# Softplus summed wholly in PSUM, and a third of the products delta times u moved from GpSimd to VectorE

**Profiler page.** One profiled execution on the slowest core, in us unless ns is written; L12 is line 12 of the kernel. 1 busy time (PEld: TensorE's weight loads), 2 busy tenths in 40 slices (PEclk: granted clock), 3 DMA queues, 4 the chain that ended last, 5 costly groups with the idle time before them and its releaser, 6 DMA issues. The chain is left out here.

```text
span 2845.4 us, 43437 instructions; the slowest of 8 cores (2802.2 to 2845.4 us)
## 1 busy us (share of the span) xinstructions
PE 2350.4 (83%) x13642; PEld 1702.7 (60%) x13642; DVE 2601.3 (91%) x2471; ACT 2341.3 (82%) x3908; POOL 2303.0 (81%) x909
## 2 busy tenths in 40 slices
PE   4988888898888888888888888887887678887599
PEld 1746666676666666666666666666665554443498
DVE  5969999999999999999999999999999977699843
ACT  3449999999999999999999999999999865477621
POOL 2349999999999999999999999999999944442310
PEclk9989999888999999999999999999999989798588
DMA  3431112111111111211112121111111259446730
GB/s 85 127 105 43 57 47 63 42 61 49 50 56 49 61 56 42 64 42 61 56 47 63 38 61 49 50 60 39 53 48 38 71 125 213 142 176 217 230 98 9
DMA packets 78970, 216.56 MB, mean 76 GB/s; under 512 B 12428, under 2 KB 17430, under 8 KB 78135
## 3 DMA queue, kind: packets, MB, share of 16 engines
q1 hardware_dynamic: 74548, 200.35, 23.3%
q0 software_dynamic: 3392, 12.98, 1.5%
q10 hardware_dynamic: 804, 0.46, 0.1%
HBM read 137.04 MB, written 76.71 MB: 75 GB/s over the span
## 5 line engine op out<-in xcount | busy, mean ns | idle before, releaser
L1337 DVE TENSOR_TENSOR_SCAN arena<-banks,carry,arena 128x512 f32<-128x512 f32 x1728 | 2046.8, 1263 | 18.5 <-ACT banks L1014 16.7
L804 POOL TENSOR_TENSOR arena<-arena 128x1536 f32<-128x1536 f32 x576 | 1972.5, 3482 | 0.2 <-issue 0.2
L1701 PE MATMUL banks<-cst,arena 128*128 128x128 f32 x10512 | 1361.4, 279 | 346.9 <-DVE arena L1337 171.2
L1701 PEld LDWEIGHTS banks<-cst,arena 128*128 128x128 f32 x10512 | 1179.0, 143 | 763.7 <-DVE arena L1337 575.6
L1014 ACT ACTIVATE banks<-arena,aneg 128x512 f32<-128x512 f32 x1728 | 1195.8, 692 | 106.4 <-DVE arena L1337 103.1
L1024 ACT ACTIVATE arena<-banks,cct 128x384 f32<-128x384 f32 x1152 | 651.2, 565 | 12.3 <-PE banks L1701 11.4
L1696 PE MATMUL banks<-arena,cst 128*128 128x512 f32 x612 | 319.1, 604 | 0.7 <-ACT arena L964 0.7
L783 POOL TENSOR_TENSOR arena<-arena 128x1024 f32<-128x1024 f32 x54 | 129.3, 2394 | 37.0 <-DVE arena L1299 37.0
L1434 DVE TENSOR_TENSOR_SCAN arena<-arena 128x768 f32<-128x768 f32 x66 | 118.2, 1814 | 4.7 <-DMA h_d<-arena 2.5
L1873 PE MATMUL banks<-y_hi,w 128*128 128x384 f32 x384 | 113.6, 374 | 0.0
L1617 PE MATMUL banks<-arena,wdl 97*128 97x512 f32 x216 | 112.9, 607 | 0.6 <-ACT cct L960 0.3
(11 more groups left out here) (158 smaller groups left out, 1954.4 us busy)
## 6 DMA issues: line engine op xcount, KB each, us to landing
arena<-bc_d SPq DMA_DIRECT2D x144, 512.0 KB, 3.8
h_d<-arena SPq DMA_DIRECT2D x96, 384.0 KB, 2.4
arena<-u_d SPq DMA_DIRECT2D x36, 256.0 KB, 4.0
z_d<-arena SPq DMA_DIRECT2D x18, 256.0 KB, 2.1
u_d<-arena SPq DMA_DIRECT2D x4, 1152.0 KB, 6.0
arena<-u_d SPq DMA_DIRECT2D x36, 128.0 KB, 4.2
yf_d<-arena SPq DMA_DIRECT2D x18, 256.0 KB, 4.3
yb_d<-arena SPq DMA_DIRECT2D x18, 256.0 KB, 4.3
```

Of the source, the lines that this page charges most:

```text
L804: pool.tensor_tensor(dbu[:, g % DBU_RING, ks, :], du[:, c % 2, ks, :], b, ALU.mult).then_inc(dBu_ready, 1)
L1337: dve.tensor_tensor_scan(h[:, g % H_RING, k, :], DA[k % 2][:, :], dbu[:, g % DBU_RING, k, :], carry[:, n, k:k + 1], ALU.mult, ALU.add).the ...
L1701: return pe.matmul(to, of, ident, start=first, stop=True, is_transpose=True, skip_group_check=True)
```

**Starting point.**

| | before |
|---|---|
| time, median of 3 runs | 2826.16 us (2823.26 to 2858.22) |
| the profiled execution's own time | 2847.2 us |
| its span on the slowest core | 2845.4 us |
| VectorE busy | 2601.3 us (91%) |
| TensorE matmul busy | 2350.4 us (83%) |
| ScalarE busy | 2341.3 us (82%) |
| GpSimd busy | 2303.0 us (81%) |
| scans on VectorE | 1728, 1263 ns each |

**Reference program.**

```python
delta = softplus(dt_r @ W_delta + b_delta)        # 768 channels x 9216 steps
def step(h, inps):                                # for each of N = 16 states n
    dA = exp(dt[:, :, None] * A)
    h = dA * h + (dt * u_t)[:, :, None] * B_t[:, None, :]
    y = einsum('bdn,bn->bd', h, C_t) + Dv * u_t
```

**Change tried.** For every delta tile of chunks 1 to 17, the constant 1 (negative, then positive) is added to the bank by matmuls with a row of ones, and 1 + e is formed in the bank itself by matmuls with minus the identity; ScalarE takes the log from the bank. The bank is then rebuilt by adding 1, e, the log, |x/2| and delta's matmul once more, and ScalarE copies it to dt. VectorE's addition is gone; VectorE multiplies tiles 0 and 1 by u, straight from the bank, and GpSimd keeps tiles 2 to 5. Chunk 0 is finished ahead of the scan as before.

```diff
+LN_SLOT, COPY_SLOT, DU_SLOT = 4, 3, 4
...
-                if (made := piece(step, DU_AT)) and made[1] % 2:
+                if (made := piece(step, DU_AT)) and made[1] in (3, 5):
                     times_u(made[0], made[1] // 2)
...
-            def minus_one_plus_exp(m, i):
-                act.wait_ge(exp_neg_done, KT * m + i + 1)
-                act.activation(ww[:, i % 2, :], ee[:, i % 2, :], ACT.Copy, bias=-1.0, scale=-1.0).then_inc(one_plus_exp, 1)
-
             def log_of_sum(m, i):
-                act.wait_ge(one_plus_exp, KT * m + i + 1)
+                act.wait_ge(sum_negated, KT * (m - 1) + i + 1)
+                act.activation(ll[:, i % 2, :], delta_bank(m, i)[:, :], ACT.Ln, scale=-1.0).then_inc(ln_done, 1)
+
+            def copy_softplus(m, i):
+                act.wait_ge(softplus_added, KT * (m - 1) + i + 1)
+                wait(act, decay_ready, KT * N * (m - 1))
+                wait(act, du_first, 2 * (m - 1))
+                wait(act, du_rest, 4 * (m - 1))
+                act.copy(dt[:, m % 2, i, :], delta_bank(m, i)[:, :]).then_inc(dt_ready, 1)
...
                     if is_state(g - 1):
                         scale_block(g - 1, k - 2)
+                    if k == COPY_SLOT and (made := piece(g, FINISH_AT)):
+                        copy_softplus(*made)
+                    if k == LN_SLOT and (made := piece(g, LOG_AT)):
+                        log_of_sum(*made)
...
-                if made := piece(g, LOG_AT):
-                    minus_one_plus_exp(*made)
...
-                if made := piece(g, LOG_AT):
-                    log_of_sum(*made)
...
-            def finish_softplus(m, i):
-                item = KT * m + i
-                dve.wait_ge(one_plus_exp, item + 1)
-                dve.wait_ge(softplus_added, 3 * (item + 1 - KT))
-                wait(dve, decay_ready, KT * N * (m - 1))
-                wait(dve, du_ready, KT * (m - 1))
-                dve.scalar_tensor_tensor(dt[:, m % 2, i, :], ww[:, i % 2, :], 1.0, delta_bank(m, i)[:, :], ALU.add, ALU.add) \
-                    .then_inc(dt_ready, 1)
+            def times_u(m, i):
+                dve.wait_ge(dt_ready, KT * m + i + 1)
+                wait(dve, dBu_ready, 2 * N * (m - 1))
+                dve.tensor_tensor(du[:, m % 2, i, :], delta_bank(m, i)[:, :], uu[m % 2][:, 0, :], ALU.mult).then_inc(du_first, 1)
...
-                    if k == 3 and (made := piece(g, FINISH_AT)):
-                        finish_softplus(*made)
+                    if k == DU_SLOT and (made := piece(g, FINISH_AT)) and made[1] < 2:
+                        times_u(*made)
...
             def delta(m, i):
...
                     pe.wait_ge(dt_ready, KT * m + i)
+                    pe.wait_ge(du_first, 2 * m + min(i, 2))
...
-            def add_to_delta(m, i, made, part):
-                pe.wait_ge(made, KT * m + i + 1)
-                pe.matmul(delta_bank(m, i)[:, :], ident, part[:, i % 2, :], start=False, stop=True, skip_group_check=True) \
-                    .then_inc(softplus_added, 1)
+            def unit(to, at, first):
+                pe.matmul(to, one_row, units[0:1, at:at + 1].broadcast_to([1, T]), start=first, stop=True, skip_group_check=True)
+
+            def add_tile(to, matrix, part):
+                return pe.matmul(to, matrix, part, start=False, stop=True, skip_group_check=True)
+
+            def negate_sum(m, i):
+                pe.wait_ge(exp_neg_done, KT * m + i + 1)
+                unit(delta_bank(m, i), 128, True)
+                add_tile(delta_bank(m, i), minus_ident[:, :], ee[:, i % 2, :]).then_inc(sum_negated, 1)
+
+            def add_correction(m, i):
+                pe.wait_ge(ln_done, KT * m + i + 1)
+                unit(delta_bank(m, i), 0, False)
+                add_tile(delta_bank(m, i), ident, ee[:, i % 2, :])
+                add_tile(delta_bank(m, i), ident, ll[:, i % 2, :])
+
+            def add_positive_part(m, i):
+                add_tile(delta_bank(m, i), ident, ab[:, i % 2, :])
+                add_tile(delta_bank(m, i), wdl[:, i * 128:(i + 1) * 128], xd[0:97, :]).then_inc(softplus_added, 1)
...
                     if is_state(g - 1):
                         turn_h(g - 1, b)
...
-                    if b == 2 and (made := piece(g, FINISH_AT)):
-                        add_to_delta(*made, ln_done, ll)
-                    if b == 3 and (made := piece(g, LOG_AT)):
-                        add_to_delta(*made, abs_done, ab)
+                    if b == 0 and (made := piece(g, FINISH_AT)):
+                        add_positive_part(*made)
+                    if b == 1 and (made := piece(g, LOG_AT)):
+                        negate_sum(*made)
...
                 if made := piece(g, LOG_AT):
-                    add_to_delta(*made, exp_neg_done, ee)
+                    add_correction(*made)
                 if is_state(g) and g % N in D_STEPS:
                     add_skip(g // N, D_STEPS.index(g % N))
```

More of the change, by code:

```diff
@@ L171, in vmamba_then_s6 @@
         f_yw = sb("f_yw", [128, 2, LAT])
-        one_row = sb("one_row", [1, 128])
+        units = ctx.enter_context(nc.sbuf_tensor("units", [1, 130], F32R))
+        one_row = units[0:1, 0:128]
+        minus_ident = sb("minus_ident", [128, 128])
         picked_thirds = ctx.enter_context(nc.sbuf_tensor("picked_thirds", [128, 2 * NDIR * PIECES], mybir.dt.uint32))
@@ L368, in vmamba_then_s6 @@
         ln_done = sem("ln_done")
+        sum_negated = sem("sum_negated")
         softplus_added = sem("softplus_added")
         dt_ready = sem("dt_ready")
-        du_ready = sem("du_ready")
+        du_first = sem("du_first")
+        du_rest = sem("du_rest")
         B_spread = [sem(f"B_spread_{q}") for q in range(2)]
@@ L604, in load_u @@
             def load_u(m):
-                wait(sp, du_ready, KT * (m - 1))
+                wait(sp, du_first, 2 * (m - 1))
+                wait(sp, du_rest, 4 * (m - 1))
                 wait(sp, xdbl_psum, m - 1)
@@ L682, in load_sums @@
                     sp.wait_ge(d_added, 2 * (NCH - 1))
-                    sp.wait_ge(du_ready, KT * (NCH - 1))
+                    sp.wait_ge(du_first, 2 * (NCH - 1))
+                    sp.wait_ge(du_rest, 4 * (NCH - 1))
                     sp.wait_ge(xdbl_psum, NCH - 1)
                 if u == 1:
-                    sp.wait_ge(du_ready, KT * NCH)
+                    sp.wait_ge(du_first, 2 * NCH)
+                    sp.wait_ge(du_rest, 4 * NCH)
                     sp.wait_ge(xdbl_psum, NCH)
@@ L764, in _ @@
         def _(pool):
-            pool.memset(one_row[:, :], 1.0).then_inc(row_set, 1)
+            pool.memset(units[0:1, 0:128].bitcast(F32), 1.0)
+            pool.memset(units[0:1, 128:130].bitcast(F32), -1.0).then_inc(row_set, 1)
             pool.memset(p_xp, 0.0).then_inc(pads_zeroed, 1)
@@ L782, in times_u @@
                 wait(pool, dBu_ready, 2 * N * (m - 1))
-                pool.tensor_tensor(du[:, m % 2, ks, :], dt[:, m % 2, ks, :], u_of(m, pair), ALU.mult).then_inc(du_ready, 2)
+                pool.tensor_tensor(du[:, m % 2, ks, :], dt[:, m % 2, ks, :], u_of(m, pair), ALU.mult) \
+                    .then_inc(du_rest if pair else du_first, 2)
             def keep_carry(g):
@@ L800, in state @@
                     ks = slice(half * HALF, (half + 1) * HALF)
-                    pool.wait_ge(du_ready, KT * c + (half + 1) * HALF)
+                    if half == 0:
+                        pool.wait_ge(du_first, 2 * (c + 1))
+                    pool.wait_ge(du_rest, 4 * c + 2 * (half + 1))
                     wait(pool, scanned, KT * (g - DBU_RING) + (half + 1) * HALF)
@@ L946, in copy_xdbl @@
                 wait(act, delta_psum, KT * m)
+                wait(act, softplus_added, KT * (m - 1))
                 wait(act, B_stored, 16 * m)
@@ L1000, in exp_of_abs, with first_log_of_sum @@
                 act.activation(ee[:, i % 2, :], ab[:, i % 2, :], ACT.Exp, scale=-2.0).then_inc(exp_neg_done, 1)
-            def minus_one_plus_exp(m, i):
-                act.wait_ge(exp_neg_done, KT * m + i + 1)
-                act.activation(ww[:, i % 2, :], ee[:, i % 2, :], ACT.Copy, bias=-1.0, scale=-1.0).then_inc(one_plus_exp, 1)
             def log_of_sum(m, i):
-                act.wait_ge(one_plus_exp, KT * m + i + 1)
+                act.wait_ge(sum_negated, KT * (m - 1) + i + 1)
[6 more added lines that the diff above has]
+                act.copy(dt[:, m % 2, i, :], delta_bank(m, i)[:, :]).then_inc(dt_ready, 1)
+            def first_log_of_sum(i):
+                act.wait_ge(one_plus_exp, i + 1)
                 act.activation(ll[:, i % 2, :], ww[:, i % 2, :], ACT.Ln, scale=-1.0).then_inc(ln_done, 1)
@@ L1054, in first_log @@
                 wait(act, first_part_added, 2 * (i - 1))
-                log_of_sum(0, i)
+                first_log_of_sum(i)
             act.preload_act_table_set("natural_log_exp_and_others")
@@ L1284, in _ @@
                     dve.drain()
```

(3 more changed lines are left out.)

**Effect.** The edit cost 4.0% of the run time.

| | before | after |
|---|---|---|
| time, undisturbed runs | 2822 to 2826 us | 2941.5, 2942.1 and 2945.8 us |
| median of all runs | 2825.19 us (6) | 2978.34 us (6) |
| ratio of the undisturbed runs | | 1.0404, 95% interval 1.0358 to 1.0451 |
| a chunk, 600 to 2100 us | 117.6 us | 123.8 us |
| of it, VectorE's idle time before scans | 0.8 us | 8.1 us |

The kernel became 4.0% slower, about 116 us. Half of the runs after the change were disturbed (3011 to 3016 us), which is why their median stands higher; all that follows goes by the others. A chunk has 96 scans, so its length is 1500 us times 96 over the number of scans in that stretch: 1225 scans before, 1163 after. VectorE's idle time is read from the same groups: 9.8 us over 12.8 chunks before, 97.6 us over 12.1 chunks after.

What follows compares the result with a forecast made beforehand. VectorE and GpSimd were taken to set the scan's pace; 2.3 us a chunk of relief, outweighed by VectorE's waits for late decays, left 1.1 us a chunk of loss over 17 chunks: 2826 + 19 = 2845 us, range 2785 to 2900.

Steps and rivals of the forecast that it cites:

- VectorE and GpSimd set the pace before, and both are relieved: Selective scan: both engines nearly always busy; each loses about 2.3 us a chunk, which alone would give 2786 us.
- TensorE's full matmuls ahead of block 1 delay decay 4, and VectorE waits: Step finishing a tile: two full matmuls (1.7 us) precede block 1, so decay 4 is ready after scan 4 is due.
- The size of that wait: VectorE waits 0.2 to 0.65 us per tile, about 1.3 us in two pairs with the skip matmul: 3 to 5 us a chunk.
- the likeliest case: Whole scan: waits take back the gain and 1.1 us a chunk more over 17 chunks, 2826 + 19 = 2845 us.
- ScalarE keeps four operations per tile: ScalarE in the scan: its operation count per tile stays four; it was busy 379 of 400 us, with two decay banks.
- The products on VectorE: VectorE gets two products a chunk, counted at 0.57 us each with overlap; GpSimd loses one product of 2.398 us.
- The way to the other side: TensorE's order leaves ScalarE its slack, waits stay under 1 us a chunk: about 2795 us, faster but within 2%.

**Why the prediction was wrong.**

It forecast 2845 us, a change within 2%, with a range of 2785 to 2900 us; the kernel took 2942 us. The main cause is that TensorE's added matmuls make one decay on ScalarE late for each tile, and VectorE waits for it. The forecast had this mechanism and gave it less than half of its size.

- **VectorE and GpSimd set the pace before, and both are relieved: held.** The forecast was 2.3 us a chunk, from six additions gone and two products come at 0.57 us each. By the starts of the single scans (ten chunks of each trace) the additions had cost 3.6 us a chunk and the products cost 1.2: 2.4 us. The durations were right (666 ns for product and addition alike).
- **TensorE's full matmuls ahead of block 1 delay decay 4, and VectorE waits: the mechanism was right, and this is the main cause.** TensorE turns h in four blocks a step, and ScalarE must scale block 1 before it gets to decay 4. In the 1500 us read, ScalarE waited 80.0 us for transposes (6.3 before the change) and VectorE 90.1 us for decays (8.7 before). With one of the full matmuls left out, and with it the x/2 of softplus, the kernel took 2862 us (one run); without the two rows of ones 2888 to 2903 us; with the positive part behind block 1 2889 to 2898 us; and with the log taken from e itself, without the ones, both additions of e and the second delta (which leaves out the correction of rounding), 2829 to 2862 us, the time of before.
- **The size of that wait: the step that failed.** The forecast was 0.2 to 0.65 us per tile and about 1.3 us where a skip matmul comes too, 3 to 5 us a chunk, and the likeliest case took 3.4 (2.3 of relief and 1.1 of loss), near the low end. Measured: 0.84 to 0.90 us of idle time per tile and 1.58 to 1.59 us with the skip matmul, which with the lost overlap of 0.09 us each is 7.2 us a chunk. Block 1 was forecast at 3.1 to 3.5 us into the step and came at 3.9; decay 4 at 4.2 to 4.6 and came at 5.0. The forecast began the step with TensorE nearly free. In the trace the correction of the step before (the row of ones, e and the log, 2.2 us) runs 0.7 us over the boundary, and block 0, the full matmuls and block 1 all stand behind it. A part of that is the matmul with one row of ones: it holds TensorE 0.41 us (1321.79 to 1322.20), and twice per tile. With 2 x 0.86 and 2 x 0.41 us the change adds 2.5 us per tile, not 2.2. The Trainium skill says on the page "TensorE: Matmul & The Clock Gate", section "Why this matters for your kernels", that a single matmul over 32 rows takes as long as one over 128; this trace agrees in kind, as one row takes 478 ns and is far from free.
- **ScalarE keeps four operations per tile: held in number, but where the log stands was put at nothing.** Before the change each decay had one other operation beside it, and the decays started 1.18 us apart, as the scans do. Now the copy stands behind a scaling between decay 3 and decay 4, and the log behind a scaling between decay 4 and decay 5. The log makes scan 5 late by 0.15 us per tile, 0.9 us a chunk. With TensorE's added work gone and the log taken from e, the copy and the log together still cost 0.42 us per tile, 2.5 us a chunk: that is why that kernel took 117.6 us a chunk, as before the change, and showed nothing of the relief. This is read from the starts of the scans; no run gave either operation a place between two decays to itself. Putting the copy behind decay 4 did not help, 2969 to 3007 us: it delayed decay 5 instead, and the product and the next delta with it, which alone cost 2.7 us a chunk.
- **The products on VectorE: a small loss.** With all of them on GpSimd again and the rest kept, the kernel took 2914 and 2920 us, and VectorE's wait for decays was the same 90 us. So about 25 of the 116 us lie there. GpSimd had been busy 399.67 of 400 us before; after the change it idled for VectorE's scans (105.1 us of 1500), and there was nothing left to relieve.
- **The sum.** By the starts of the scans a chunk grew from 117.5 to 123.9 us, 6.4 us or 109 us over 17 chunks, of 116 measured. The terms are -3.6 us for the additions, 1.2 for the products, 7.2 for the late decay 4, 0.9 for the log's place, and 0.7 elsewhere in the chunk. The rest of the 116 us lies outside the stretch that was read and isn't taken apart.
- **The way to the other side**, that TensorE's order leaves ScalarE its slack and the waits stay under 1 us a chunk, did not come about: VectorE's idle time was 8.1 us a chunk.

**What to carry to other kernels.**

When work moves to an engine with room to spare, its share of busy time is no price: follow that engine through one step in its program order, from the last thing it can't start early, and see what waits behind each new instruction. Here 2.5 us per tile on TensorE cost VectorE, two waits further on (for ScalarE, and ScalarE for TensorE), 1.2 us per tile. Between ScalarE and the scans lie only two decay banks; that they are too few to hide such a delay is argued, as no run had more of them. The same step-by-step reading belongs to the engine in between: here two operations between the same two decays cost 0.15 us per tile even where TensorE was in time. When a delay is mended by moving an instruction, look for the next consumer of the same result: with the positive part behind block 1 ScalarE waited 61 us less for the scaling, and 31.5 us more for the copy.

**What the runs showed that was not expected.**

- A matmul with a single row of weights and 512 columns in reduced fp32 lasted 478 ns and held TensorE 0.41 us until the next one, against 0.43 us for each of the two parts of a full fp32 matmul over 128 rows.
- Taking 0.86 us off TensorE per tile (the matmul that adds x/2 again, left out) gave 80 us in its one run, or 0.78 us per tile over 102 tiles: almost all of it came through a chain of three engines.
- The engine that looked fullest before, GpSimd (399.67 of 400 us busy), gave no speed when a product of 2.4 us per chunk was taken from it and VectorE was held up elsewhere.
- A scan that waits loses more than its idle time shows: scans in a row start 1.175 us apart and last 1.263 us each, so a wait also costs the 0.09 us of overlap, and the timeline shows short waits as one row of scans that lasts longer (14.36 us for twelve, not 14.18 to 14.20).
